# GNN kernel, two layers on 6250 nodes: six one-hot slots made ahead of the builds, the dense path's first tiles inside the end of phase one, 21 dense blocks

## The chip, the cores and the metric

The kernel runs on one core of one Trainium2 chip. The metric is the device time of one execution in microseconds. It has five engines that matter here: PE (matmul), DVE (vector), ACT (scalar), POOL (here it only issues indirect DMAs) and SP (issues the plain DMAs). Each runs its own list of instructions in order and waits on semaphores.

## What is computed

A graph with 6250 nodes (256 features, padded to 49 blocks of 128) and 200000 edges, sorted by destination. All in float32.

```python
# layer 0: sums, maxima and means of edge attributes (96 wide) by destination, then an MLP
out1 = segment_sum(edge_attr, dst)
out2 = where(cnt > 0, segment_max(edge_attr, dst), 0)
out3 = out1 / maximum(cnt, 1)
h  = relu(concat([x, out1, out2, out3, u]) @ W1 + b1) @ W2 + b2      # 608 -> 1024 -> 256
x1 = layernorm(x + h + x)
# layer 1: weighted sum of the neighbours' x1, then an MLP with layer norms
agg = segment_sum(x1[src] * edge_weight[:, None], dst) + epsilon * x1
h  = relu(LN(agg @ w1.T + b1)); h = relu(LN(h @ w2.T + b2))            # 256 -> 512 -> 256
y  = layernorm(x1 + h)
```

## The kernel before

Edges are cut into 49 steps of 4096 (8 groups of 128 x 4 columns). Nodes are cut into 49 blocks of 128.

**Phase one** (layer 0) runs 49 steps. In step s PE multiplies the edge attributes with one-hot matrices (`sums`, L741) and, for block m = s - 2, runs the first MLP (`hidden_of_x`, `hidden_of_edges`, `second`: L764, L796). DVE makes the next one-hot matrix (L1381), takes maxima over gathered attributes (L1524) and normalises the block (`norm0`), and ACT stores it to `x1_d` in DRAM. POOL gathers 8 pieces of attributes a step (L665). In the steps marked `dense` POOL also gathers the block's edge list (L672), which SP stores to `list_d`; `pipelined` runs these for steps below 22 = `DENSE`, the later steps without lists. The last two blocks have no step beside them: `last1(m)` for 47, then for 48.

**Phase two** (layer 1) has two ways to aggregate.

The *dense path* serves blocks 0 to `DENSE` - 1. For a block b DVE prepares its list (`prepare`: low and high part of the source number, weight; L1437 to L1442), PE turns these into PSUM (`pairs`, L856), and DVE makes one-hot slots from them (`make`, three operations, L1458 to L1462) in a ring of `OH_RING` slots. PE multiplies each slot (`build_piece`, two slots a piece; L871), ACT copies the result into the block's adjacency (L1115). That is pieces r = 0 to 3. Pieces r = 4 to 7 are the four quarters of x1 times adjacency over all 49 blocks (`sum_piece`, L885), and ACT copies the sum out. `READY` slots are made before the loop, `MADE` says how many in each piece. The second MLP of block b - 1 (`den`) is spread over the pieces of block b: on PE `first2` at r = 0 (L901), `turn_h2` at r = 2 (L907), `second2` at r = 4 (L913).

The *gathered path* serves blocks from `DENSE` on, that is the edge steps from `FIRST` = `DENSE` - 1 on. In a step s POOL gathers x1 rows of its edges from `x1_d` (L685, 32 gathers, four for each of the 8 buffers `gath`; they go in two halves, and a half's buffers are free when PE has multiplied that half of the step before, `msg_ps`). PE multiplies each half with DVE's weighted one-hot matrix (`messages`, a group of 32 records, L833), ACT copies, PE turns the step's messages at the start of the next (`turn_messages`, L844), DVE adds them into `acc`. The MLP of these blocks (`gat`) has its own places in the pieces, by j, the number of the piece within the step.

The loop of phase two goes by steps; `first_piece(s)` deals the `DENSE` x 8 pieces out evenly over the steps. `messages(s, 0)` comes after the step's third piece, `messages(s, 1)` after its last. POOL starts when all x1 rows are stored (`all_x1`). SP loads the second layer's weights (`load_second_layer`, `w1_in`) over the first layer's after the last `z_ps`, and PE, ACT and DVE wait for these weights before the loop. The arena (the ell and attribute buffers of phase one) is reused for the gather buffers and the first three ring slots; the slots after those lie in the first layer's weights. After the loop `last2` finishes the last blocks.

## Time and profile before

| | us |
|---|---|
| median of 3 runs | 2140.8 (2136.02 to 2142.55) |
| profiled execution, its own time | 2141.45 |
| its span, first to last instruction | 2139.6 |
| busy PE, DVE, POOL, ACT | 1946.3, 1610.4, 1530.4, 492.7 |
| granted PE clock, mean | 0.977 of 2.4 GHz |
| phase one ends (last x1 normalised) | 844.3 |
| phase two's last group of messages starts | 2099.05 |

How to read it: the profile is one execution. A busy share tells who could be the bound; who is, is told by the waits. In a timeline a row is a run of like instructions, its start and busy time, and in brackets the idle time of the engine before it and what ended that. PE records of a run overlap a little, so that what a run costs is read from its start to the next one's start. A float32 product has two records. "issue" is time in which the engine waited for nothing that the profile shows.

### The profile page before, as it was taken

Reading aid. Unit: us, or ns where it says so; the run is one execution under the profiler, and the core shown is the slowest. Engines: PE = TensorE matmul, PEld = TensorE weight load, DVE = VectorE, ACT = ScalarE, POOL = GpSimd, SP = SyncE. Lnnn points to the kernel's source line nnn. Section 1 sums busy time; section 2 is a strip of 40 time slices with the busy share of each in tenths; the row PEclk is TensorE's granted clock in tenths of the full one; section 3 lists DMA queues with packets and bytes.
Section 4 is the critical chain, followed back from the end, with each engine's and each line's share of the span. In section 5 each row is a group of like instructions: output and inputs, shape, how many; then the busy total and the mean of one; then the engine's idle time right before and its main releaser. Section 6 shows DMA issues by size and latency. Waiting matters only on the chain.

```text
span 2139.6 us, 48283 instructions
## 1 busy us (share of the span) xinstructions
PE 1946.3 (91%) x18352; PEld 1749.9 (82%) x18352; DVE 1610.4 (75%) x2720; ACT 492.7 (23%) x1412; POOL 1530.4 (72%) x1378
## 2 busy tenths in 40 slices
PE   1689999999999997899999999999999999999996
PEld 1578988889999997888888788887888888888884
DVE  7677877888888884677867787787777777787774
ACT  3111222222222221122222222222222222222221
POOL 4778778877878770777777777677667777676770
PEclk9999999999999999899999999999999999999998
DMA  5777677677878872333333333333333333333340
GB/s 183 246 234 236 224 246 248 232 256 248 266 243 262 255 246 70 102 105 103 106 104 106 109 110 107 99 105 106 98 99 101 104 103 106 92 105 95 104 105 14
DMA packets 197775, 325.28 MB, mean 152 GB/s; under 512 B 57660, under 2 KB 151985, under 8 KB 197630
## 3 DMA queue, kind: packets, MB, share of 16 engines
q0 software_dynamic: 75312, 205.57, 32.1%
q1 hardware_dynamic: 115004, 111.23, 16.2%
q10 hardware_dynamic: 7314, 6.50, 0.9%
q8 instruction: 96, 1.57, 0.3%
q14 instruction: 49, 0.40, 0.1%
HBM read 377.37 MB, written 14.34 MB: 183 GB/s over the span
## 4 chain that ended last, share of the span: by engine, by line
PE 62%; DVE 16%; POOL 6%; DVEq 6%; issue 5%; DMA 3%; ACT 2%; POOLq 0%; ACTq 0%
PE segB L885 17%; PE hidA L764 10%; PE hidB L764 9%; PE zb L796 7%; DVEq L1233 6%; POOL arena L685 5%; PE segA L833 4%; PE segA L741 3%; PE hidA L871 2%; PE hidB L871 2%; DVE arena L1524 2%; DMA arena<-attr_in,ell_idx 2%; PE maxb L913 2%; PE zb L901 2%; POOL arena L665 2%
## 5 line engine op out<-in xcount | busy, mean ns | idle before, releaser
L685 POOL DMA_INDIRECT arena<-x_d,src_t x896 | 917.2, 1024 | 368.1 <-issue 267.5
L665 POOL DMA_INDIRECT arena<-attr_in,ell_idx x392 | 552.4, 1409 | 148.2 <-issue 93.3
L885 PEld LDWEIGHTS segB<-by_node,x_sb 128*128 128x128 f32 x4312 | 491.4, 192 | 19.4 <-issue 12.5
L885 PE MATMUL segB<-by_node,x_sb 128*128 128x128 f32 x4312 | 497.9, 276 | 4.1 <-ACT by_node L1115 3.9
L1524 DVE TENSOR_TENSOR arena<-arena 128x3072 f32<-128x3072 f32 x98 | 250.6, 2557 | 44.9 <-DMA arena<-attr_in,ell_idx 41.2
L796 PE MATMUL zb<-first_layer,hT 128*128 128x256 f32 x784 | 180.4, 384 | 3.8 <-ACT hT L1055 3.8
L796 PEld LDWEIGHTS zb<-first_layer,hT 128*128 128x128 f32 x784 | 147.1, 193 | 22.7 <-issue 3.9
L871 PE MATMUL hidA<-arena 128*128 128x98 f32 x848 | 117.5, 283 | 25.8 <-DVE arena L1462 20.3
L871 PEld LDWEIGHTS hidA<-arena 128*128 128x128 f32 x848 | 107.3, 196 | 39.2 <-issue 20.9
L1115 ACT ACTIVATE by_node<-hidA 128x392 f32<-128x392 f32 x176 | 88.0, 500 | 196.4 <-PE hidA L871 196.3
L1427 DVE TENSOR_TENSOR arena<-arena,segA 128x320 f32 x28 | 13.7, 488 | 154.1 <-PE segA L844 153.9
L833 PE MATMUL segA<-arena,onehot 128*32 128x256 f32 x1792 | 118.2, 408 | 2.6 <-DMA arena<-x_d,src_t 2.6
L871 PE MATMUL hidB<-arena 128*128 128x98 f32 x848 | 115.5, 281 | 0.0
L871 PEld LDWEIGHTS hidB<-arena 128*128 128x128 f32 x848 | 106.6, 197 | 0.0
L1115 ACT ACTIVATE by_node<-hidB 128x392 f32<-128x392 f32 x176 | 88.1, 500 | 66.7 <-PE hidB L871 66.6
L764 PE MATMUL hidA<-xT_b,first_layer 128*128 128x128 f32 x784 | 100.7, 282 | 0.0
L741 PEld LDWEIGHTS segA<-arena,onehot 128*32 128x32 f32 x3136 | 67.5, 113 | 38.1 <-issue 19.6
L741 PE MATMUL segA<-arena,onehot 128*32 128x96 f32 x3136 | 79.1, 255 | 21.2 <-DMA arena<-attr_in 11.1
L764 PEld LDWEIGHTS hidA<-xT_b,first_layer 128*128 128x128 f32 x784 | 91.7, 192 | 7.0 <-issue 0.3
L833 PEld LDWEIGHTS segA<-arena,onehot 128*32 128x32 f32 x1792 | 56.0, 116 | 49.0 <-issue 20.3
L764 PE MATMUL hidB<-xT_b,first_layer 128*128 128x128 f32 x784 | 95.5, 275 | 0.0
L1055 ACT ACTIVATE hT<-hidA,bias 128x128 f32<-128x128 f32 x196 | 56.0, 368 | 162.3 <-PE hidA L764 158.0
(225 smaller groups left out, 3550.4 us busy)
## 6 DMA issues: line engine op xcount, KB each, us to landing
arena<-attr_in SPq DMA_DIRECT2D x98, 768.0 KB, 6.1
arena<-x_d,src_t POOLq DMA_INDIRECT x896
arena<-attr_in,ell_idx POOLq DMA_INDIRECT x392
xT_b<-xT_in SPq DMA_DIRECT2D x49, 128.0 KB
xn_b<-x_in SPq DMA_DIRECT2D x49, 128.0 KB
x_d<-x_sb ACTq DMA_DIRECT2D x49, 128.0 KB
y_out_d<-onehot SPq DMA_DIRECT2D x49, 128.0 KB
rinv_b<-rinv_d SPq DMA_DIRECT2D x49, 48.0 KB
```

The costliest lines, as they stand in the source:

```text
L665: pool.indirect_dma_start(ell[s.par][:, j * CHUNK * EF:(j + 1) * CHUNK * EF], None, t["attr"], bass.IndirectOffsetOnAxis(ap=ell_idx[s.par] ...
L685: pool.indirect_dma_start(gath[g][:, c, :], None, x1_d, bass.IndirectOffsetOnAxis(ap=src_t[s % 2][:, g * COLS + c:g * COLS + c + 1], axis= ...
L741: mm = pe.matmul(seg[0][g * WIN:(g + 1) * WIN, half * EF:(half + 1) * EF], onehot[s.par][:, half * 16 + g * COLS + c, :], attr[half][:, g ...
L764: mm = pe.matmul(hid[half][:, c * P:(c + 1) * P], w[:, h * P:(h + 1) * P], x, start=(first and c == 0 and n == 0), stop=(last and n == len ...
L796: mm = pe.matmul(zb[:, 0:D], hT[:, c, :], w0b[:, c, :], start=(c == 0), stop=(c == HC0 - 1))
L833: mm = pe.matmul(msgb[q * WIN:(q + 1) * WIN, 0:D], onehot[0][:, g * COLS + c, :], gath[g][:, c, :], start=(c == 0), stop=(c == COLS - 1))
L871: mm = pe.matmul(to[:, :, 2 * j:2 * j + 2], one[:, pair, :], place_of[:, pair, :], start=True, stop=True)
L885: mm = pe.matmul(aggb[:, k * P:(k + 1) * P], x1_sb[:, q, k * P:(k + 1) * P], adj[:, q, :], start=(q == order[0] and k == 0), stop=(q == or ...
L1055: relu = act.activation(hT[:, c, :], hid[half][:, q * P:(q + 1) * P], ACT.Relu, bias=bias0[:, c:c + 1])
L1115: act.activation(adj[:, :, n:n + 2 * FILL], adjb[f % 2][:, 0:BLOCKS * 2 * FILL] .rearrange("p (q n) -> p q n", q=BLOCKS), ACT.Copy).then_i ...
L1233: dve.drain()
L1524: tt(slots[:, :, 0:n * EF], slots[:, :, 0:n * EF], slots[:, :, n * EF:2 * n * EF], ALU.max)
```

## The change

- `DENSE` goes from 22 to 21 and `FIRST` with it from 21 to 20. Lists are gathered in phase one for `LISTS` = 24 blocks.
- The first step of the gathered path does only its second half (`halves_before` counts this), and the last group of the last step, all padding, isn't gathered.
- The ring has six slots; the first layer's tile grows by 1344 elements a partition for the sixth. `READY` is 6, `MADE` is (1, 1, 0, 0, 1, 2, 2, 1).
- `last1s` on PE puts `pairs(0)` between the last two blocks. `last1s` on DVE puts `prepare(0)` before the normalisation of block 47, slots 0 and 1 before that of block 48, and slots 2 to 5 behind it. SP loads the first two lists in `last1`.
- Each user of the second layer's weights waits for them at its first use. `sum_piece` waits for all x1 at its first.
- The dense MLP moves back by one piece from `turn_h2` on. `store_y` of a dense block is issued at r = 1 of the block after next.
- In PSUM `pairs` uses `segB` and `hidB`, the builds use `wide` and `misc`, the sums `hidA`.

```diff
@@ -53,14 +53,15 @@
 W0_PIECES = D // P + 3 + 2 + 1
-DENSE = 22
+DENSE = 21
+LISTS = DENSE + DENSE % 2 + 2
 FIRST = DENSE - 1
 FILL = 4
-OH_RING = 5
-MADE = (1, 2, 1, 0, 1, 1, 1, 1)
-READY = 4
+OH_RING = 6
+MADE = (1, 1, 0, 0, 1, 2, 2, 1)
+READY = 6
 SPAN = 3 * P
@@ -120,7 +121,7 @@
         step(at(n), at(n - 2) if n >= 2 else None, True)
-    for lo, hi, dense in ((2, DENSE // 2, True), (DENSE // 2, STEPS // 2, False)):
+    for lo, hi, dense in ((2, LISTS // 2, True), (LISTS // 2, STEPS // 2, False)):
         with eng.Fori(lo, hi) as it:
@@ -133,6 +134,11 @@
+def halves_before(s, half):
+
+    return max((s - FIRST) * 2 + half - 1, 0)
+
+
 def made_before(k):
@@ -174,7 +180,9 @@
-        first_layer = sb("first_layer", [P, (KC + 3 + KC) * HID0 + D])
+        W0_COLS = (KC + 3 + KC) * HID0 + D
+        W_COLS = W0_COLS + 1344
+        first_layer = sb("first_layer", [P, W_COLS])
@@ -185,7 +193,7 @@
         ident = sb("ident", [P, P])
-        ones = sb("ones", [P, P])
+        ones = sb("ones", [P, 8])
         iota_f = sb("iota_f", [P, WIDE])
@@ -273,7 +281,7 @@
         acc = [piece(KC * SPAN).rearrange("p (c n) -> p c n", c=KC) for j in range(2)]
-        taken[0], end2 = 0, (KC + 3 + KC) * HID0 + D
+        taken[0], end2 = 0, W_COLS
@@ -283,7 +291,7 @@
         g1c, be1c = (later(HC1) for _ in range(2))
-        ring += [ring_slot(later(PAIR)) for j in range(2)]
+        ring += [ring_slot(later(PAIR)) for j in range(3)]
         assert len(ring) == OH_RING
@@ -363,7 +371,7 @@
-        msgb, aggb, adjb, pairb = seg[0], seg[1], hid, [wide, misc]
+        msgb, aggb, adjb, pairb = seg[0], hid[0], [wide, misc], [seg[1], hid[1]]
@@ -384,7 +392,7 @@
                   stats_d, mv_d, std_d, rstd_d)
-        list_d = nc.dram_tensor("list_d", [DENSE, P, SLOTS * 2], I32).ap()
+        list_d = nc.dram_tensor("list_d", [LISTS, P, SLOTS * 2], I32).ap()
@@ -509,6 +517,12 @@
                 load_x(m)
+                if not m.last():
+                    for j in range(2):
+                        sp.wait_ge(list_in[j], LISTS // 2 * 16)
+                        sp.wait_ge(list_out[j], (LISTS // 2 - 1) * 16)
+                    load_list(0)
+                    load_list(1)
@@ -549,7 +563,7 @@
                 i = s - FIRST
-                wait(sp, msg_ps, (i - 1) * 2)
+                wait(sp, msg_ps, halves_before(s - 1, 0))
                 wait(sp, wonehot_ready, i - 1)
@@ -573,25 +587,20 @@
                         store_y(gat, s - 3 - DENSE, s - 3)
-                    if r == 7 and b >= 1:
-                        store_y(den, b - 1, b - 1)
+                    if r == 1 and b >= 2:
+                        store_y(den, b - 2, b - 2)
-                for j in range(2):
-                    store_list(at(DENSE - 2 + j))
-                for j in range(2):
-                    sp.wait_ge(list_out[j], DENSE // 2 * 16)
                 sp.wait_ge(onehot_ready, STEPS)
                 edges(FIRST)
-                load_list(0)
-                load_list(1)
                 sp.wait_ge(z_ps, BLOCKS)
                     phase2(s)
+                store_y(den, DENSE - 2, DENSE - 2)
                 store_y(gat, STEPS - 3 - DENSE, STEPS - 3)
@@ -653,7 +662,7 @@
-                wait(pool, list_in[s.par], s.uses * 16 if dense else DENSE // 2 * 16)
+                wait(pool, list_in[s.par], s.uses * 16 if dense else LISTS // 2 * 16)
                 wait(pool, ell_used, s.i - 1)
@@ -677,10 +686,10 @@
                 pool.wait_ge(edge_in[s % 2], i // 2 * 48 + 48)
-                for half in range(2):
-
-                    last_row = wait_for_bound(msg_ps, i * 2 - 1 + half, NP - 1)
-                    for g in range(half * 4, half * 4 + 4):
+                for half in range(1 if i == 0 else 0, 2):
+
+                    last_row = wait_for_bound(msg_ps, i * 2 - 2 + half, NP - 1)
+                    for g in range(half * 4, min(half * 4 + 4, GROUPS - (s == STEPS - 1))):
                         for c in range(COLS):
@@ -817,16 +826,22 @@
+            def last1s(m, n):
+                last1(m)
+                pairs(0)
+                last1(n)
+
             def messages(s, half):
                 i = s - FIRST
-                if half == 0:
+                if half == 0 or i == 0:
                     pe.wait_ge(wonehot_ready, i + 1)
                     wait(pe, msg_added, i)
-                else:
-                    pe.wait_ge(msg_copied, i * 2 + 1)
+                if half == 1:
+                    wait(pe, msg_copied, halves_before(s, 1))
                 for g in range(half * 4, half * 4 + 4):
-                    pe.wait_ge(gath_in[g], i * 16 * COLS + 16 * COLS)
+                    if s < STEPS - 1 or g < GROUPS - 1:
+                        pe.wait_ge(gath_in[g], (i + half) * 16 * COLS)
                 for c in range(COLS):
@@ -838,11 +853,12 @@
                 pe.wait_ge(select1_ready, i + 1)
-                pe.wait_ge(msg_copied, i * 2 + 2)
+                pe.wait_ge(msg_copied, halves_before(s + 1, 0))
+                lo = 1 if i == 0 else 0
                 for k in range(KC):
-                    for half in range(2):
+                    for half in range(lo, 2):
                         mm = pe.matmul(msgb[:, k * WIDE:(k + 1) * WIDE], msg_nat[half][:, k * P:(k + 1) * P],
-                                       select[s % 2][:, half, :], start=(half == 0), stop=(half == 1))
+                                       select[s % 2][:, half, :], start=(half == lo), stop=(half == 1))
                 mm.then_inc(msgT_ps, 1)
@@ -850,6 +866,8 @@
                 pe.wait_ge(prep_ready, b + 1)
+                if b == 0:
+                    pe.wait_ge(seg_added, STEPS)
                 wait(pe, ring_ready, (b - 1) * PIECES)
@@ -874,6 +892,8 @@
+                if b == 0 and r == 0:
+                    pe.wait_ge(x1_ready, BLOCKS)
                 order = [(b + 1 + q) % BLOCKS for q in range(BLOCKS)]
@@ -896,6 +916,8 @@
                 pe.wait_ge(c.agg_ready, n + 1)
+                if n == 0:
+                    pe.wait_ge(w1_in, 16 * 8)
                 wait(pe, c.out_var, n)
@@ -960,9 +982,9 @@
                         first2(den, b - 1)
-                    if r == 2 and b >= 1:
+                    if r == 3 and b >= 1:
                         turn_h2(den, b - 1)
-                    if r == 4 and b >= 1:
+                    if r == 5 and b >= 1:
                         second2(den, b - 1)
@@ -971,7 +993,8 @@
                     if j == 2:
-                        messages(s, 0)
+                        if s > FIRST:
+                            messages(s, 0)
                         if m >= DENSE:
@@ -995,10 +1018,7 @@
             with pe.If(is_fast(pe)):
-                pipelined(pe, phase1, each(last1))
-                pairs(0)
-                pe.wait_ge(w1_in, 16 * 8)
-                pe.wait_ge(x1_ready, BLOCKS)
+                pipelined(pe, phase1, last1s)
                 for s in range(FIRST, STEPS):
@@ -1088,7 +1108,7 @@
                 i = s - FIRST
-                act.wait_ge(msg_ps, i * 2 + half + 1)
+                act.wait_ge(msg_ps, halves_before(s, half) + 1)
@@ -1096,6 +1116,8 @@
                 act.wait_ge(c.h1T_ps, n + 1)
+                if n == 0:
+                    act.wait_ge(w1_in, 16 * 8)
                 wait(act, c.h2_ps, n)
@@ -1146,19 +1168,19 @@
                         relu_turned(gat, m - 1 - DENSE)
-                    if r == 3 and b >= 1:
+                    if r == 4 and b >= 1:
                         relu_turned(den, b - 1)
                         keep_sums(b)
-                    if j == 2:
+                    if j == 2 and s > FIRST:
                         copy_messages(s, 0)
                         deviation2(den, b - 1, den.h1_var, den.h1_std)
-                    if r == 5 and b >= 1:
+                    if r == 6 and b >= 1:
                         deviation2(den, b - 1, den.out_var, den.out_std)
-                    if r == 6 and b >= 1:
+                    if r == 7 and b >= 1:
                         deviation2(den, b - 1, den.y_var, den.y_std)
@@ -1208,7 +1230,6 @@
                 pipelined(act, phase1, each(lambda m: block0(m, True)))
-                act.wait_ge(w1_in, 16 * 8)
                 for s in range(FIRST, STEPS):
@@ -1322,7 +1343,7 @@
-            ts(bad[0:1, 5:6], start[0:1, DENSE:DENSE + 1], float(FIRST * STEP), None, ALU.is_lt)
+            ts(bad[0:1, 5:6], start[0:1, DENSE:DENSE + 1], float(FIRST * STEP + STEP // 2), None, ALU.is_lt)
@@ -1386,7 +1407,7 @@
                 dve.wait_ge(edge_in[s % 2], i // 2 * 48 + 48)
-                wait(dve, msg_ps, i * 2)
+                wait(dve, msg_ps, halves_before(s, 0))
                 tt(dloc[:, :].rearrange("p (g c) -> p g c", c=COLS),
@@ -1482,6 +1503,8 @@
                 dve.wait_ge(c.h1_ps, n + 1)
+                if n == 0:
+                    dve.wait_ge(w1_in, 16 * 8)
                 wait(dve, c.h1T_ps, n)
@@ -1636,18 +1659,13 @@
-            def last1(m):
-                mean(m, True)
-
-                norm0(m)
-
             def phase2(s):
                         hidden_moments(den, b - 1)
-                    if r == 5 and b >= 1:
+                    if r == 6 and b >= 1:
                         out_moments(den, b - 1)
@@ -1667,9 +1685,9 @@
                         hidden_normed(den, b - 1)
-                    if r == 5 and b >= 1:
+                    if r == 6 and b >= 1:
                         out_normed(den, b - 1, b - 1)
-                    if r == 6 and b >= 1:
+                    if r == 7 and b >= 1:
                         y_normed(den, b - 1)
@@ -1705,6 +1723,18 @@
+            def last1s(m, n):
+                mean(m, True)
+                prepare(0)
+                norm0(m)
+                mean(n, True)
+                dve.wait_ge(seg_ps, 2 * STEPS)
+                make(0)
+                make(1)
+                norm0(n)
+                for j in range(2, READY):
+                    make(j)
+
             def edge_by_edge(k, from_ps, to, add):
@@ -1731,13 +1761,9 @@
                 window_matrix(at(0))
-                pipelined(dve, phase1, each(last1))
+                pipelined(dve, phase1, last1s)
                 for j in range(2):
                     dve.memset(acc[j], 0.0)
-                prepare(0)
-                dve.wait_ge(w1_in, 16 * 8)
-                for n in range(READY):
-                    make(n)
                 for s in range(FIRST, STEPS):
```

## Rows read from the trace of the kernel before

**Rows 1.** Page, busy time: us (share of the span) and instructions of an engine.

```profile
PE 1946.3 (91%) x18352; PEld 1749.9 (82%) x18352; DVE 1610.4 (75%) x2720; ACT 492.7 (23%) x1412; POOL 1530.4 (72%) x1378
```

**Rows 2.** Table by stretches: busy of each engine, granted clock, DMA share, GB/s.

```profile
950.00:1500.00 550.00, 518.98 (x4499) 455.39 (x4497) 421.96 (x729) 134.52 (x341) 417.51 (x408) 0.98 0.37 106
```

**Rows 3.** Page, costliest groups: busy and mean ns, idle before and what ended it.

```profile
L685 POOL DMA_INDIRECT arena<-x_d,src_t x896 | 917.2, 1024 | 368.1 <-issue 267.5
```

**Rows 4.** Waits, 850 to 2140 us: waiter, releaser, total us, times, longest.

```profile
POOL arena L685 <- issue: 267.5, 868, 1.6
...
POOL arena L685 <- PE segA L833: 48.4, 27, 6.9
...
PE maxb L907 <- DVE chunk_max L1493: 25.6, 16, 1.9
...
PE hidA L871 <- DVE arena L1462: 20.3, 11, 6.9
...
PE segA L833 <- DMA arena<-x_d,src_t: 2.6, 2, 2.2
```

**Rows 5.** Timeline of POOL: start, us, engine, line, instruction, idle before and releaser.

```profile
849.85 1.00 POOL L685 DMA_INDIRECT arena<-x_d,src_t  x1 [52.19 <-DMA x_d<-x_sb]
...
975.18 1.00 POOL L685 DMA_INDIRECT arena<-x_d,src_t  x1 [0.30 <-issue]
...
2082.05 1.00 POOL L685 DMA_INDIRECT arena<-x_d,src_t  x1 [0.30 <-issue]
```

**Rows 6.** Timeline of PE between the phases.

```profile
838.42 3.62 PE L796 MATMUL zb<-first_layer,hT 128*128 128x256 f32 x16
...
854.52 2.00 PE L871 MATMUL hidA<-arena 128*128 128x98 f32 x8 [6.85 <-DVE arena L1462]
...
884.69 16.34 PE L885 MATMUL segB<-by_node,x_sb 128*128 128x128 f32 x144 [0.59 <-ACT by_node L1115]
```

**Rows 7.** Timeline of DVE between the phases.

```profile
842.08 0.42 DVE L1567 TENSOR_TENSOR z<-zb,x2b 128x256 f32<-128x256 f32 x1 [10.47 <-PE zb L796]
...
844.38 1.50 DVE L1736 MEMSET arena<- 128x768 f32 x2
...
851.22 0.97 DVE L1458 TENSOR_TENSOR arena<-wide,col_of 128x784 f32<-128x784 f32 x1 [4.51 <-DMA first_layer<-be_in]
...
854.29 0.96 DVE L1458 TENSOR_TENSOR arena<-wide,col_of 128x784 f32<-128x784 f32 x1
...
866.54 0.18 DVE L1437 TENSOR_SCALAR low_i<-lists 128x64 int32<-128x64 int32 x1
...
867.63 0.19 DVE L1390 TENSOR_TENSOR dloc<-dst_t,base_f 128x32 f32<-128x32 int32 x1
...
870.58 0.97 DVE L1458 TENSOR_TENSOR arena<-wide,col_of 128x784 f32<-128x784 f32 x1 [0.16 <-issue]
```

**Rows 8.** Timeline of PE in phase two.

```profile
978.18 3.42 PE L833 MATMUL segA<-arena,onehot 128*32 128x256 f32 x32 [2.24 <-DMA arena<-x_d,src_t]
...
1974.89 5.62 PE L885 MATMUL segB<-by_node,x_sb 128*128 128x128 f32 x48
1980.35 1.25 PE L844 MATMUL segA<-select,xT_b 128*128 128x160 f32 x8
...
1989.19 1.03 PE L871 MATMUL hidA<-arena 128*128 128x98 f32 x8
...
1990.96 1.10 PE L871 MATMUL hidA<-arena 128*128 128x98 f32 x8
...
2099.05 1.93 PE L833 MATMUL segA<-arena,onehot 128*32 128x256 f32 x32
```

**Rows 9.** Timeline of DVE in phase one: one-hot matrices of steps 4, 25, 48.

```profile
105.11 1.23 DVE L1381 TENSOR_TENSOR onehot<-dloc,iota_f 128x1024 f32<-128x1024 f32 x1
...
449.60 1.23 DVE L1381 TENSOR_TENSOR onehot<-dloc,iota_f 128x1024 f32<-128x1024 f32 x1 [0.15 <-issue]
...
789.16 1.23 DVE L1381 TENSOR_TENSOR onehot<-dloc,iota_f 128x1024 f32<-128x1024 f32 x1
```

## Prediction

> **What bounds the kernel now.** I read the page's busy times first, then the table by stretches, then the waits, then the timelines around the end of phase one. PE is busy 91% of the span and POOL 72% [rows 1]; in a stretch of phase two that excludes both ends PE is busy 519 of 550 us, POOL 418, DVE 422 [rows 2]. POOL's share understates it: of its 896 gathers each takes 1.024 us, and 0.30 us of issue, not counted as busy, stands before each [rows 3, 4], so 418 busy means some 96% occupied. The waits then say which of the two is late: POOL stood 48.4 us for a message group of PE (L833, which frees its gather buffers), PE stood 2.6 us for a gather [rows 4]. So PE sets the end of phase two and POOL follows close behind it. As a check: from the first gather at 849.85 to the end of the last at 2083.05 are 1233.2 us [rows 5]; less 48.4 of waiting that is 1184.8 for 896, 1.322 us each.
>
> Between the phases neither is busy: PE ends phase one with the run at 838.42, DVE makes its first one-hot slot from 851.22 on, after a 4.51 us wait for the second layer's weights, and block 0's first sum starts at 884.69 [rows 6, 7].
>
> **The change, part by part.**
>
> *One dense block fewer on PE.* A block costs PE four sum quarters, three of 5.46 us (1974.89 to 1980.35) and a longer one of 5.9 (52 for 48 records): 22.3; eight slots of 1.78 (1989.19 to 1990.96): 14.2; its pairs 0.5. Sum 37.0. The 49 second-layer evaluations stay 49. Added between block 0's first sum and the last message group: 56 groups instead of 54 before that point, at 1.9 (3.7 us), and one more turning of messages, 1.1 (run at 1980.35) [rows 8]. Before, that stretch was 2099.05 - 884.69 = 1214.4 us of wall [rows 6, 8]. My list of its work at full rate (22 sums 491, 168 slots 299, 54 groups 101, 27 turnings 29, pairs 10, second layers some 184) comes to 1114, so 9% is waits, issue gaps and slow clock. After: 1214.4 - 37.0 + 3.7 + 1.1, and 3 for the 9% on what left: 1179.5 us, if PE loses as much per work as now.
>
> *Half a step and a step more on POOL.* 29 steps of 32 gathers, less the first half (16) and the last group (4): 908 for 896. 12 x 1.322 = 15.9 us more. POOL alone takes 908 x 1.322 = 1200.4 us.
>
> *Two more list steps in phase one* (24 for 22, since the lists are now counted up to an even loop bound). The one-hot matrices of phase one come every (449.60 - 105.11)/21 = 16.40 us while lists are gathered and every (789.16 - 449.60)/23 = 14.76 us afterwards [rows 9]. 2 x 1.64 = 3.3 us later for everything behind. Bounds 0 and 7 (twice that: the last of these steps are uneven). These steps are on the path, since nothing else fills them.
>
> *pairs(0) between the last two blocks on PE:* 0.5 to 0.7 us on PE's path. prepare(0) and make(0), make(1) on DVE lie in its idle 10.47 us ahead of the last normalisation [rows 7]: 1.1 + 2 x 3.07 = 7.2 us, free; had the wait not been there the last x1 and all gathers would start by that much later. The list loads on SP pass no one: SP has nothing else to issue there.
>
> *The start of phase two.* All in times of before; 4.0 us (3.3 + 0.7) are added at the end. PE builds slots 0 and 1 at once after 842. DVE is through with x1 at 844.3 and makes slots 2 to 5 by 856.7 at 3.07 each; the two clears of 1.5 us end at 858.2, slot 6 at 861.3, then prepare(1), 1.1, at 862.4. PE has pairs(1) behind slot 3, so it stands from 852 to about 863: the wait that takes the place of the old one. Then pairs(1), and slots 4 to 7, the first one or two at half clock (2.00 us for a run of eight that otherwise takes 1.03 [rows 6, 8]); DVE has slot 7 by 868.4, after weighting, 2.95 [rows 7]. Block 0's sums start at about 874, not 884.7: 10.7 earlier, bounds 872 (all at full clock) and 880 (all four slots at half). With the 4.0: 878. The removed wait for the weights is part of this gain; the weights are due only at block 1's start and long landed. The first gather is still behind the last x1 store: 849.85 + 4.0 = 853.9.
>
> *Six slots, the moved second layer.* These touch PE's idle: 25.6 us for the hidden normalisation ahead of L907 and 20.3 for a slot (L1462) [rows 4]. The turning moves one piece back, from r = 2 to 3, so that the normalisation has a piece of 3.6 us more; six slots and the order (1,1,0,0,1,2,2,1) leave only two to be made while a block is built. Worth between 0 and 45 us to PE alone. Against it: DVE waits for PE's second product until after sum quarter r = 5, then has five slots and the last normalisations left, about 24 us, and enters the next block some 5 us behind PE: pairs(b + 1) may stall it 1 to 3 us a block, 20 to 60 us in all. I take the two as near even to somewhat better. New places in PSUM, the smaller ones tile and the skipped last group on PE cost nothing: each use still has the same two or more runs between it and its reader.
>
> **The two sums.** PE: 878 + 1179.5 = 2057.5 at its last message group. POOL: 853.9 + 1200.4 = 2054.3, landing 2.0 later (the gather of 975.18 ended at 976.18, the group that waited for it began at 978.18 [rows 5, 8]): 2056.3. They agree to 1 us, so after the change POOL is the bound and PE has what the six slots save as slack. From the start of the last group to the end are 2139.6 - 2099.05 = 40.5 us, whose chain the change doesn't touch. That makes a span of 2098; where two chains of equal length meet 57 times each is sometimes late, as POOL was for 48.4 us when PE was 1 us per group slower; I add 3. Span 2101, and 1.85 for what lies around it (2141.45 - 2139.6): 2103. The profiled run is 0.65 us above the median of the three, so no correction. That is 38 us or 1.8% less than now.
>
> **Rivals.**
> (a) PE stays the bound because DVE's lag at pairs(b + 1) costs more than the six slots save: 20 blocks at 1 us net are 20 us: 2057.5 + 20, span 2118, time 2120. For it: DVE is busy 77% of phase two [rows 2] and gets more to do late in a block. Against: the gains at L907 and L1462 are of the same size. 0.17.
> (b) The gain is given back by half: POOL's waits for PE don't belong to PE's slower pace but to uneven pieces, and half of them (24 us) stay on top of 2101, together with a start at 880 and 7 us in phase one: 2135. Time within 0.3% of now. 0.05.
> (c) Slower: the gathers are the bound today and their waits are the handshake itself, one buffer of each half being refilled only after its group. Then all 48.4 us stay, and 15.9 + 3.3 + 0.7 come on top: 2139.6 + 19.9 + 1.85 = 2161. It decides where more than 28 of the 48.4 us survive. Against: the waits are put down to PE's L833, and PE waited only 2.6 us for gathers; a bound chain makes others wait. 0.05.
> (d) Slower through the clock: where PE waited 2.24 us for a gather, at 978.18, the group then ran 3.42 us, not 1.93, at half clock. If nearly each of the 57 groups now waits like that, 57 x 1.7 = 97 us of PE work is added to a PE path of about 2011 (overhead down to 5%): last group at 2108, time 2150. It decides from 1.6 us a group on. Against: it stops itself, because a slowed PE no longer waits. 0.03.
> The Trainium skill (TensorE: Matmul & The Clock Gate, section "HAM oscillation — how this bites in real kernels") tells of this as a rule against such a change: an array that waits for a transfer at every tile keeps falling to half rate, and pays at every tile. By that rule (d) would be the result; the trace agrees for the single group at 978.18 and shows no series of them.
>
> **How the numbers follow.** Forecast 0.70 at 2103; (a) 0.17, (b) 0.05, (c) 0.05, (d) 0.03. Low end: no cost in phase one (-3.3), no added waits (-3), gathers at 1.305 for part of the 908 (-5): 2092. High end: (a) with DVE's lag 1.3 us a block, 2127. Something over 0.3%, about 6 us, is what a measurement of this kernel tells from no change. Faster: forecast and (a), 0.87. Same: (b), 0.05. Slower: (c) and (d), 0.08.
>
> **What would show it.** In the profile after: first gather near 854, block 0's first sum near 878; PE's wait for gathers grown from 2.6 to tens of us and POOL's for L833 fallen from 48.4 to under 10, with 908 gathers ending near 2054; the chain of the end mostly POOL. Rival (a) shows as PE waiting at the pairs (L856) for DVE's weight; (d) as a granted clock under 0.95 in phase two. Wrong from the start would be a first gather later than 860, or a tail longer than 40 us because PE comes to it cold.

## The result

The changed kernel takes 2107.4 us (median of 4 runs, 2104.24 to 2110.12) against 2139.14 for the kernel before on the same chip (2136.02 to 2142.55): a ratio of 0.9851, 95% interval 0.9828 to 0.9873, or 32 us less. The prediction said 2103 (2092 to 2127). The profiled execution took 2106.25 us, its span is 2104.4. Lines have moved: gathers L685 are L694, messages L833 are L848, sums L885 are L905, builds L871 are L889, `pairs` L856 is L874, `first2` L901 is L923, `turn_h2` L907 is L929, the last step of a slot L1462 is L1483.

Page of the changed kernel: span, busy times, granted clock in 40 slices, the chain that ended last by engine, the group of the gathers (as [rows 1, 3]).

```profile
span 2104.4 us, 47667 instructions
## 1 busy us (share of the span) xinstructions
PE 1900.8 (90%) x18054; PEld 1710.7 (81%) x18054; DVE 1589.9 (76%) x2700; ACT 484.7 (23%) x1396; POOL 1542.0 (73%) x1392
...
PEclk9789999999999999899999999999999999999998
...
PE 49%; POOL 27%; issue 11%; DVE 8%; DVEq 3%; DMA 2%; ACT 1%; POOLq 0%; ACTq 0%
...
L694 POOL DMA_INDIRECT arena<-x_d,src_t x908 | 926.0, 1020 | 329.9 <-issue 272.0
```

POOL holds 27% of the chain. The same line on the page of before has 6% for it:

```profile
PE 62%; DVE 16%; POOL 6%; DVEq 6%; issue 5%; DMA 3%; ACT 2%; POOLq 0%; ACTq 0%
```

Now the waits of PE and of POOL from 850 us on (as [rows 4]): who waited for whom, total us, times, longest.

```profile
PE segA L848 <- DMA arena<-x_d,src_t: 40.5, 16, 7.3
PE zb L923 <- DVE agg_in L1494: 16.0, 11, 2.5
PE hidB L874 <- DVE weight L1463: 10.7, 2, 9.6
PE wide L889 <- ACT by_node L1137: 10.2, 17, 1.5
...
PE maxb L929 <- DVE chunk_max L1516: 1.2, 1, 1.2
...
POOL arena L694 <- PE segA L848: 4.6, 15, 0.3
```

The two places are exchanged. PE waits 40.5 us for gathers where it waited 2.6, POOL 4.6 us for PE where it waited 48.4. PE's wait for the hidden normalisation at `turn_h2` went from 25.6 to 1.2, and for slots (L1483) PE has no row left. One wait has grown: 16.0 us for DVE's input of the second layer (`agg_in`) at `first2`, L923, where it was 1.0 at L901 before.

The start of phase two, timelines of PE and POOL (as [rows 5, 6]):

```profile
866.55 0.48 PE L874 MATMUL hidB<-ident,low 128*64 128x64 f32 x4 [9.63 <-DVE weight L1463]
...
877.17 10.96 PE L905 MATMUL hidA<-by_node,x_sb 128*128 128x128 f32 x96 [0.68 <-ACT by_node L1137]
...
854.33 0.99 POOL L694 DMA_INDIRECT arena<-x_d,src_t  x1 [53.30 <-DMA x_d<-x_sb]
```

The end, timelines of PE (two groups of messages) and POOL (as [rows 5, 8]):

```profile
1980.26 3.62 PE L848 MATMUL segA<-arena,onehot 128*32 128x256 f32 x32 [2.57 <-DMA arena<-x_d,src_t]
...
2063.55 1.93 PE L848 MATMUL segA<-arena,onehot 128*32 128x256 f32 x32
...
2055.91 1.00 POOL L694 DMA_INDIRECT arena<-x_d,src_t  x1 [0.30 <-issue]
```

First gather 854.33, first sum 877.17, last gather through at 2056.91, last group 2063.55. From the last group to the end are 40.9 us, 40.5 before. The last group to wait for a gather began at 1980.26, and ran 3.62 us where others take 1.93. In the 83 us after it PE waits for no gather any more.

### The profile page after: what moved, and what is told of

Same layout as the page of the kernel before. It is cut to its first block, busy times and chain, and to the rows that moved or that the text cites. A ratio compares the mean times of both kernels' runs of the same rounds, so it can differ in the third digit from the quotient of the medians.

```text
span 2104.4 us, 47667 instructions
## 1 busy us (share of the span) xinstructions
PE 1900.8 (90%) x18054; PEld 1710.7 (81%) x18054; DVE 1589.9 (76%) x2700; ACT 484.7 (23%) x1396; POOL 1542.0 (73%) x1392
## 4 chain that ended last, share of the span: by engine, by line
PE 49%; POOL 27%; issue 11%; DVE 8%; DVEq 3%; DMA 2%; ACT 1%; POOLq 0%; ACTq 0%
POOL arena L694 26%; PE hidA L773 11%; PE hidB L773 10%; PE zb L805 8%; PE hidA L905 7%; PE segA L750 3%; DVEq L1254 3%; PE segA L848 2%; PE segB L762 1%; PE wide L889 1%; PE misc L889 1%; DMA arena<-x_d,src_t 1%; PE maxb L935 1%; POOL arena L674 1%; DVE arena L1547 1%
## 5 line engine op out<-in xcount | busy, mean ns | idle before, releaser
L694 POOL DMA_INDIRECT arena<-x_d,src_t x908 | 926.0, 1020 | 329.9 <-issue 272.0
L905 PEld LDWEIGHTS hidA<-by_node,x_sb 128*128 128x128 f32 x4116 | 469.1, 192 | 18.3 <-issue 15.6
L905 PE MATMUL hidA<-by_node,x_sb 128*128 128x128 f32 x4116 | 475.6, 276 | 1.1 <-ACT by_node L1137 0.7
L848 PE MATMUL segA<-arena,onehot 128*32 128x256 f32 x1824 | 122.9, 414 | 40.5 <-DMA arena<-x_d,src_t 40.5
L848 PEld LDWEIGHTS segA<-arena,onehot 128*32 128x32 f32 x1824 | 60.8, 116 | 83.9 <-issue 56.6
L1137 ACT ACTIVATE by_node<-wide 128x392 f32<-128x392 f32 x168 | 83.7, 498 | 190.4 <-PE wide L889 189.2
L889 PEld LDWEIGHTS wide<-arena 128*128 128x128 f32 x672 | 85.6, 196 | 18.5 <-issue 17.3
L750 PE MATMUL segA<-arena,onehot 128*32 128x96 f32 x3136 | 79.1, 255 | 23.5 <-DVE onehot L1402 11.9
L750 PEld LDWEIGHTS segA<-arena,onehot 128*32 128x32 f32 x3136 | 67.5, 114 | 40.2 <-issue 20.0
L1137 ACT ACTIVATE by_node<-misc 128x392 f32<-128x392 f32 x168 | 83.8, 499 | 61.1 <-PE misc L889 60.7
L889 PE MATMUL wide<-arena 128*128 128x98 f32 x672 | 91.4, 280 | 5.7 <-ACT by_node L1137 5.7
L889 PE MATMUL wide<-first_layer 128*128 128x98 f32 x672 | 91.5, 280 | 4.4 <-ACT by_node L1137 4.4
L1114 ACT ACTIVATE xT_b<-segA 128x256 f32<-128x256 f32 x57 | 21.8, 383 | 308.9 <-PE segA L848 308.9
```

Source lines behind the costliest of these rows:

```text
L694: pool.indirect_dma_start(gath[g][:, c, :], None, x1_d, bass.IndirectOffsetOnAxis(ap=src_t[s % 2][:, g * COLS + c:g * COLS + c + 1], axis= ...
L750: mm = pe.matmul(seg[0][g * WIN:(g + 1) * WIN, half * EF:(half + 1) * EF], onehot[s.par][:, half * 16 + g * COLS + c, :], attr[half][:, g ...
L848: mm = pe.matmul(msgb[q * WIN:(q + 1) * WIN, 0:D], onehot[0][:, g * COLS + c, :], gath[g][:, c, :], start=(c == 0), stop=(c == COLS - 1))
L889: mm = pe.matmul(to[:, :, 2 * j:2 * j + 2], one[:, pair, :], place_of[:, pair, :], start=True, stop=True)
L905: mm = pe.matmul(aggb[:, k * P:(k + 1) * P], x1_sb[:, q, k * P:(k + 1) * P], adj[:, q, :], start=(q == order[0] and k == 0), stop=(q == or ...
L1137: act.activation(adj[:, :, n:n + 2 * FILL], adjb[f % 2][:, 0:BLOCKS * 2 * FILL] .rearrange("p (q n) -> p q n", q=BLOCKS), ACT.Copy).then_i ...
```

## The experiments

Two theories were set against each other. **G:** at 21 blocks the gathers carry phase two; PE has slack that gains and losses of its own disappear in. **P:** PE sets the end as before, and its gains and losses count in full. All times are medians, with the ratio to the kernel before from the same chip and its 95% interval. Differences between kernels are those of the medians; by the ratios they come out 3 to 5 us lower wherever the changed kernel is the one compared with, and no conclusion turns on that. None of these kernels leaves work out.

### One block more, one block less

```diff
-DENSE = 21
+DENSE = 22
```

> The changed kernel with 22 dense blocks instead of 21 (FIRST 21, 24 lists as in it), all else of the change kept. 876 gathers instead of 908. Theory G (the gathers carry phase two of the changed kernel, PE stands 40.5 us for them and runs slow after each wait): POOL would be through at about 2012, so PE sets the end; its work grows by 37.0 - 3 = 34 us, but the waits of 40.5 and the slow stretches behind them (10 waits with a group of 3.0 to 3.6 us) go: last group near 2042 to 2050 instead of 2063.6, time 2085 to 2095. Theory P (PE still sets the end in the changed kernel and its waits for gathers are covered by nothing): 34 us more, time 2141.

Measured: 2078.5 us, 0.9703 (0.9680 to 0.9726). Page, waits and the last group of this kernel:

```profile
span 2075.8 us, 48201 instructions
...
PE 60%; DVE 21%; DVEq 9%; issue 4%; DMA 3%; POOL 2%; ACT 1%; POOLq 0%; ACTq 0%
...
PE zb L929 <- DVE z L1516: 12.0, 8, 4.9
PE hidB L874 <- DVE weight L1463: 11.8, 3, 9.6
PE wide L889 <- ACT by_node L1137: 9.8, 18, 1.1
...
POOL arena L694 <- PE segA L848: 4.9, 10, 1.0
...
2034.93 1.93 PE L848 MATMUL segA<-arena,onehot 128*32 128x256 f32 x32
```

PE never waits for a gather here: the last one was through at 2016.09, 19 us ahead of the last group. The POOL share of the chain is 2%, and the time is 29 us below the changed kernel although PE has 32 us more work (37.0 for the block, less two groups and a turning). It is also 6.5 us below the range that G gave; how much PE would gain was underestimated here too. P is out, and so is the count of 21: the change's other parts make PE so much faster that the block moved off it was moved too far.

```diff
-DENSE = 21
+DENSE = 20
```

> The changed kernel with 20 dense blocks (FIRST 19, 22 lists). 940 gathers instead of 908, and two list steps fewer in phase one. Theory G: 32 x 1.32 = 42 us more of gathers, 3.3 less in phase one: 2107 + 39 = 2146, PE waits for gathers well over 80 us. Theory P: PE has 34 us less to do: 2070.

Measured: 2138.48 us, 0.9972 (0.9952 to 0.9992): 31 us more than the changed kernel, with less work on PE, and 7.5 less than the 2146 expected. Its wait for gathers, first and last gather, last group:

```profile
PE segA L848 <- DMA arena<-x_d,src_t: 84.0, 21, 8.0
...
854.88 0.99 POOL L694 DMA_INDIRECT arena<-x_d,src_t  x1 [53.15 <-DMA x_d<-x_sb]
...
2091.88 1.00 POOL L694 DMA_INDIRECT arena<-x_d,src_t  x1 [0.30 <-issue]
...
2096.86 1.93 PE L848 MATMUL segA<-arena,onehot 128*32 128x256 f32 x32
```

PE's wait has doubled to 84.0. From first to last gather's end are 1238.0 us for 940, against 1202.6 for 908: 35.4 more, where 42 were expected. The gathers got a little shorter (1012 ns in the mean for 1020), and the last group follows 4.0 us behind the last gather, not 6.6. The 3.3 us for two list steps less didn't show either: the first gather is at 854.88, for 854.33 with two more. G holds, at 1.1 us for each gather added.

### More gathers without less work on PE

```diff
 def halves_before(s, half):
-    return max((s - FIRST) * 2 + half - 1, 0)
+    return max((s - FIRST) * 2 + half, 0)
...
-                for half in range(1 if i == 0 else 0, 2):
+                for half in range(2):
...
-                    for g in range(half * 4, min(half * 4 + 4, GROUPS - (s == STEPS - 1))):
+                    for g in range(half * 4, half * 4 + 4):
```

(and PE and ACT do the first half too)

> The changed kernel (21 dense blocks) with a whole first step (its first half gathered and multiplied too) and with the last group gathered: 928 gathers instead of 908. G: 20 x 1.32 = 26 us more, 2131 to 2134, and PE's wait for gathers grows to 60 us. P: one group and half a turning more, 2.4 us: 2110.

Measured: 2133.46 us, 0.9956 (0.9941 to 0.9971); 26.1 more than the changed kernel for 20 gathers, and PE's wait for gathers 62.0. That is what G said, 1.3 us each (1.1 by the ratios). The half step and the skipped last group are worth 26 us of the change.

### The start of phase two

```diff
-                prepare(0)
                 norm0(m)
                 mean(n, True)
-                dve.wait_ge(seg_ps, 2 * STEPS)
-                make(0)
-                make(1)
                 norm0(n)
-                for j in range(2, READY):
+                prepare(0)
+                dve.wait_ge(seg_ps, 2 * STEPS)
+                for j in range(READY):
                     make(j)
```

(and PE has `pairs(0)` behind the last block too)

> The changed kernel with pairs(0), prepare(0) and all six slots put behind the last two blocks of phase one again. PE's first sum comes some 9 to 12 us later (888 instead of 877.2); the first gather 0.7 us earlier. G: PE has slack until the last waits for gathers, and loses only what isn't given back: 2106 to 2110. P: 2117 to 2119.

Measured: 2105.14 us, 0.9825 (0.9802 to 0.9848), 2 us less; the intervals overlap. The first sum of this kernel:

```profile
887.41 2.81 PE L905 MATMUL hidA<-by_node,x_sb 128*128 128x128 f32 x23 [0.68 <-ACT by_node L1137]
```

It is 10.2 us later than in the changed kernel, and the time is the same. PE's wait for gathers fell from 40.5 to 37.0. The 10 us that the prediction read from the start are real on PE and worth nothing at 21 blocks.

With 22 blocks, where PE sets the end, the wait of 9.63 us at `pairs(1)` (first row of the start above) was taken away:

```diff
                 make(1)
+                for j in range(2):
+                    dve.memset(acc[j], 0.0)
                 norm0(n)
-                for j in range(2, READY):
+                make(2)
+                make(3)
+                prepare(1)
+                for j in range(4, READY):
                     make(j)
```

> As the changed kernel with 22 dense blocks (2078.5), but prepare(1) right after slot 3 and the two clears of acc ahead of the last normalisation. PE's 9.6 us at pairs(1) go, and the slow clock behind: PE's first sum at about 867 to 870 instead of 877.6. PE sets the end at 22 blocks: 2069 to 2072. If the gathers set it after all: 2078.

Measured: 2079.76 us, 0.9715 (0.9690 to 0.9739): no gain. Two of its PE rows at the start and one in the tail:

```profile
868.04 1.93 PE L889 MATMUL wide<-arena 128*128 128x98 f32 x8 [3.99 <-DVE arena L1483]
...
872.36 12.85 PE L905 MATMUL hidA<-by_node,x_sb 128*128 128x128 f32 x113 [0.68 <-ACT by_node L1137]
...
2043.53 3.78 PE L935 MATMUL maxb<-first_layer,hT 128*128 128x256 f32 x8 [1.28 <-ACT hT L1123]
```

The wait is gone, but the last four slots come one by one, the eighth behind the weighting of the messages: PE waits four times, 7.7 us together, the longest time 3.99, and the two runs behind that one take 1.93 and 1.92 us, not 1.06. The first sum is 27.2 us behind the last x1 (845.13), against 30.2 in the other (877.56 behind 847.37): 3 us. Now PE waits 3.0 us for gathers where it waited for none, so that POOL is close behind. The last group was 1.9 us earlier, and then the tail, 43.5 us for 40.9, gave it back: the second product at 2043.53 ran 3.78 us, for 2.00 of its like in the changed kernel. The step of my expectation that failed is the slots of the same block, which DVE makes one after the other whatever comes first.

### Five slots

```diff
-OH_RING = 6
-MADE = (1, 1, 0, 0, 1, 2, 2, 1)
-READY = 6
+OH_RING = 5
+MADE = (1, 2, 1, 0, 1, 1, 1, 1)
+READY = 4
```

> The changed kernel with the ring of the kernel before: five slots, READY 4, MADE (1,2,1,0,1,1,1,1). If the gathers carry phase two (G), the idle of PE for slots (20 to 30 us as before, at L1483) is taken from its 40.5 us of waiting for gathers: 2107 to 2117. If PE sets the end (P): all of it comes on top, 2127 to 2140.

Measured at 21 blocks: 2117.57 us, 0.9881 (0.9856 to 0.9906), 10 more, at the upper end of what G gave. PE's waits:

```profile
PE wide L889 <- DVE arena L1483: 22.7, 11, 4.1
PE wide L889 <- DVE first_layer L1483: 15.0, 11, 4.1
...
PE segA L848 <- DMA arena<-x_d,src_t: 9.7, 7, 4.7
```

The same edit with `DENSE` = 22:

> As the changed kernel with 22 dense blocks (2078.5), but five slots, READY 4 and the old MADE. At 21 blocks this cost 10 us, with 30 us of PE's waits for gathers gone for it. At 22 all of it comes on top: 35 to 45 us (37.7 waited at L1483 in that run and slow clock behind the longer ones), 2114 to 2124. If PE's waits for slots were only moved gather waits: 2089.

Measured at 22 blocks: 2133.03 us, 0.9957 (0.9939 to 0.9975), 54.5 more than with six slots, 9 above the upper end of what was expected. Its waits, and one of PE's rows:

```profile
PE wide L889 <- DVE arena L1483: 19.6, 18, 3.9
PE wide L889 <- DVE first_layer L1483: 17.9, 11, 4.3
...
POOL arena L694 <- PE segA L848: 56.1, 26, 8.3
...
1541.62 1.96 PE L889 MATMUL wide<-first_layer 128*128 128x98 f32 x8 [4.28 <-DVE first_layer L1483]
```

Nearly the same waits for slots, 37.7 and 37.5 us, cost 10 us where PE has slack, with the gather waits down from 40.5 to 9.7, and 54.5 where it has none. (The profiled executions are 50.0 apart, since this one was among the fastest of its kernel.) What lies beyond the waits can be read from the stretch between first sum and last group, with six slots and with five (length, then busy time of PE, PEld, DVE, ACT, POOL, granted clock):

```profile
878.00:2034.90 1156.90, 1124.66 (x9957) 1002.00 (x9955) 905.66 (x1566) 286.29 (x726) 872.98 (x858) 1.00 0.37 106
...
874.00:2085.50 1211.50, 1149.13 (x9958) 1022.59 (x9957) 906.53 (x1569) 285.85 (x726) 876.18 (x861) 0.98 0.36 101
```

The stretch is 54.6 us longer: PE is idle 30.1 us more (62.4 for 32.2), and the same matmuls take 24.5 us more at a lower granted clock, 0.98 for 1.00. The last row above shows one such place: a run of eight that begins behind a wait of 4.28 takes 1.96 us, not 1.06.

And the six slots alone, in the kernel before:

```diff
-OH_RING = 5
-MADE = (1, 2, 1, 0, 1, 1, 1, 1)
-READY = 4
+OH_RING = 6
+MADE = (1, 1, 0, 0, 1, 2, 2, 1)
+READY = 6
```

> The kernel before (22 dense blocks, PE the bound) with six slots, READY 6 and MADE (1,1,0,0,1,2,2,1), all six made at its old place behind phase one, the MLP at its old pieces. If the slots were what PE lacked (20.3 + 11.8 us waited at L1462, 50 us of 63 between the kernel before and the changed one with 22 blocks): 20 to 30 us faster, ratio 0.986 to 0.991. If the six slots only pay with the moved MLP (rival (a), DVE late in a block): within 6 us of before.

Measured: 2115.59 us, 0.987 (0.9844 to 0.9897), 26 us less than before. Its waits on the lines of before:

```profile
PE hidA L871 <- DVE arena L1462: 8.0, 2, 7.6
PE maxb L907 <- DVE chunk_max L1493: 5.7, 8, 1.2
...
POOL arena L685 <- PE segA L833: 20.4, 16, 4.6
```

Both rows shrank, 20.3 to 8.0 and 25.6 to 5.7. I take it that with slots ready DVE comes to the normalisation earlier as well; this was not traced. The ring and its order alone bring 26 of the 32 us of the whole change.

### The dense MLP at its old pieces

```diff
-                    if r == 3 and b >= 1:
+                    if r == 2 and b >= 1:
                         turn_h2(den, b - 1)
-                    if r == 5 and b >= 1:
+                    if r == 4 and b >= 1:
                         second2(den, b - 1)
```

(and ACT, DVE and SP alike)

> The changed kernel (21 dense blocks) with the dense MLP's steps at their old pieces on PE, ACT and DVE, and its store at r = 7 again. PE's idle ahead of the turning of the hidden layer (25.6 us before, 1.2 after) comes back. Theory G (the gathers carry phase two at 21 blocks): most is taken from the 40.5 us of waiting for gathers: 2107 to 2113. Theory P (PE's own work adds up): 2107 + 24 = 2131.

Measured at 21 blocks: 2108.52 us, 0.9838 (0.9813 to 0.9862), 1.1 more (by the ratios 3 less), so no difference. PE's waits:

```profile
PE segA L847 <- DMA arena<-x_d,src_t: 23.5, 7, 5.6
...
PE maxb L928 <- DVE chunk_max L1515: 5.5, 7, 1.2
```

The same edit with `DENSE` = 22:

> As the changed kernel with 22 dense blocks (2078.5), but the dense MLP at its old pieces. Here PE never waits for a gather, so nothing can take the cost in: theory G+P (two chains, PE's is the longer at 22 blocks) says 15 to 25 us more, 2094 to 2104. If the moved MLP is worth nothing by itself: 2079.

Measured at 22 blocks: 2101.4 us, 0.9816 (0.9788 to 0.9845), 22.9 more than with the MLP moved. Waits of PE and of POOL:

```profile
PE zb L922 <- DVE agg_in L1493: 13.8, 11, 3.1
...
PE maxb L928 <- DVE chunk_max L1515: 5.7, 9, 1.2
...
POOL arena L693 <- PE segA L847: 24.5, 22, 4.3
```

One edit, worth 1 us or 23 us by which chain is the longer. At 21 blocks the gather waits took it in (23.5 for 40.5). The row at L928 isn't the 25.6 of before, since the slots are there now. The 22.9 are spread over several lines (PE for `agg_in` 13.8 where it was 6.6, POOL for its buffers 24.5 where it was 4.9), and I didn't trace them further.

### List steps of phase one

```diff
-LISTS = DENSE + DENSE % 2 + 2
+LISTS = 32
```

> The changed kernel with 32 list steps in phase one instead of 24, nothing else. If a list step costs what the prediction read from the one-hot matrices (1.64 us each): the first gather 13 us later, time 2107 + 13 = 2120. If the uneven steps of the earlier part had another cause (the start, the DMA state): no change, 2107.

Measured: 2117.61 us, 0.9885 (0.9858 to 0.9912), 10.2 more. The first gather:

```profile
865.17 1.00 POOL L694 DMA_INDIRECT arena<-x_d,src_t  x1 [53.06 <-DMA x_d<-x_sb]
```

That is 10.84 us later than in the changed kernel for 8 list steps: 1.36 each. The mechanism holds: list steps are on the path. The price is less sure. Seven kernels with 24 list steps and the same work up to the last x1 have their first gather between 852.00 and 855.73, and against these a step costs 1.2 to 1.6 us, so that 1.64 isn't refuted.

### A version that beats both

22 blocks, `prepare(1)` early, and the list gathers of blocks 22 and 23, which nobody reads, left to `DENSE`:

```diff
-                pipelined(pool, phase1, lambda m, n: None)
+                pipelined(pool, phase1, lambda m, n: None, DENSE)
```

(`pipelined` takes the bound as an argument, and SP waits for 22 lists)

> As the one with prepare(1) early, and the list gathers stop at 22 blocks (two list steps fewer in phase one, the stores still run to step 23). By the price of 1.64 us a list step: 3.3 us less than that kernel, 2066 to 2069. If those steps cost nothing: the same.

Measured: 2072.87 us (2071.08 to 2076.86), 0.9673 (0.9651 to 0.9695): 68 us less than before, 35 less than the changed kernel, but 4 above the upper end of what was expected. Against the one with `prepare(1)` early the intervals still touch, and in the profiled executions the two first gathers are 1.1 us apart (849.97 and 851.11). That the list steps give 2 to 3 us fits; 7, the difference of the medians, is more than they explain. With 20 blocks two list steps less gave nothing that could be seen, so the part of this edit isn't settled.

## Why the prediction was right, and where it was not

- **The time:** 2103 against 2107.4, in the range; 38 us forecast, 32 measured.
- **POOL's sum** held. First gather 853.9 forecast, 854.33 measured; last gather through at 2054.3, measured 2056.91; waits of POOL under 10, measured 4.6; a gather costs (1202.6 - 4.6) / 908 = 1.319 us, forecast 1.322. The full first step shows that it counts: 20 gathers, 26 us.
- **The start:** PE stood at `pairs(1)` for 9.63 us where 11 were forecast, first sum 877.17 for 878. Right in the terms that the rows show. But its 10.7 us were worth nothing at 21 blocks (late start: 2105.14), as follows from POOL being the bound; the prediction listed them only in PE's sum.
- **PE's sum failed.** The step is "I take the two as near even to somewhat better": six slots and the moved MLP (0 to 45 us gained) against DVE's lag at `pairs(b + 1)` (20 to 60 us lost). The kernel with 22 blocks shows PE's stretch free of gathers: 2034.93 - 877.56 = 1157.4 us, with work at full rate of about 1115 by the prediction's list (54 groups, 22 blocks): 4% lost where it was 9%. So the term was 100 - 42 = 58 us gained, above the 45 given as its upper bound. Apart from the 9.63 us at `pairs(1)`, PE's waits at L874 in the changed kernel are some 2 us in all, not 20 to 60. What the 58 are is read from the same stretch of the kernel before, beside the one with 22 blocks shown above:

```profile
885.00:2099.00 1214.00, 1147.90 (x9962) 1014.89 (x9960) 906.95 (x1569) 286.64 (x727) 890.01 (x870) 0.99 0.36 102
```

PE's idle time fell by 34 us (66.1 to 32.2), and nearly the same number of matmuls took 23 us less, 1124.66 for 1147.90. The prediction priced the rows of waiting and not the slow work behind them. Its two rows weren't the right ones either: 6.9 of the 20.3 us for slots are the wait at 854.52 [rows 6], which it had counted in the start, and this row it left out:

```profile
PE hidA L871 <- DVE first_layer L1462: 11.8, 7, 3.2
```

- **What hid this error.** By PE's stretch with 22 blocks, PE's path at 21 blocks would without gathers have its last group 32 us before 2034.9, near 2003, not at 2057.5. The agreement of the two sums to 1 us was false. The time came out since POOL's chain was the longer one and its sum was right: an error of 54 us in PE's sum had no effect because it lay below. On PE's side that is luck; an error of that size the other way would have missed the range.
- **"Two chains of equal length meet 57 times":** I added 3 us. The measured lag of the last group behind the last gather is 6.6 us instead of 2.0, in which PE works off what it is late by. Right size, and the cause is like it only in part: the two chains aren't of equal length. That PE is late by its uneven pieces and slow work behind waits is my reading, not a test.
- **Rival (a)** fell at 21 and 22 blocks with six slots. DVE's lag shows at another place, `agg_in` at L923 (16.0 us at 21 blocks, 6.6 at 22). With five slots, DVE is the one PE waits for, 37.5 us at the slots.
- **Rivals (b) and (c)** fell: 4.6 of the 48.4 us of POOL's waits were left. They were PE's lateness, not the handshake.
- **Rival (d)** was there in part: 9 of the 57 groups, all behind a wait for a gather, ran between 2.56 and 3.64 us instead of 1.93, and the granted clock of the stretch from 950 to 1500 us is 0.98 still, as in [rows 2]. The kernel before has 8 of 56 at 2.76 to 3.57 us, only one of them behind a gather and the others behind runs that had waited for a slot or a normalisation; with 22 blocks there are none. So the slow groups changed their cause more than their number. The Trainium skill's rule (TensorE: Matmul & The Clock Gate, section "HAM oscillation — how this bites in real kernels"), by which an array that waits for a transfer at every tile pays at every tile, is borne out here in the 9 groups and not tested in full, since 16 of the 57 groups waited and 7 of these ran at full rate. At 20 blocks PE waited 84.0 us, 18 of its groups were slow and the mean clock was 0.954, and the time still went by the gathers. As the prediction said, it stops itself.
- **Sums of the rivals.** (b) counts 3.3 us of phase one twice and should read 2133, not 2135. (c) keeps the 16 us by which the last group of before trails the last gather (2083.05 to 2099.05); with the gathers as the bound it comes to 2147, not 2161. (d) takes 1.7 us a group where the row of 3.42 gives 1.5, and comes to 2139, not 2150, which is no slower than before. The sign "a tail longer than 40 us" couldn't tell anything, as the kernel before has 40.5.
- **Where the gain comes from,** by the chain of kernels, medians (by the ratios each differs by up to 3 us): six slots alone -26 (2115.6); the early start, the half step, the padding group and the PSUM places on top -14 (2101.4, 22 blocks, MLP at its old pieces); the MLP moved -23 (2078.5); the 22nd block off PE +29 (2107.4). The shares depend on the order. The -14 wasn't taken apart, and 21 blocks alone in the kernel before weren't run.

## What to carry to other kernels

When work is moved from the engine that is late to one that is nearly late, and the same change also removes the first one's waits, each alone may be right and both together too much: size the waits first, then balance. An edit's worth is no number of its own; the moved MLP was worth 1 us or 23, the ring of six 10 or 54.5, by which chain was the longer. So measure each part at the balance point that you mean to keep, and measure the balance (here one constant, 20, 21, 22) last and again.

## What was not expected of the hardware

- Waits cost more than their rows where nothing takes them in: with 37.5 us of waits for slots the stretch was 54.6 us longer, 24.5 of them the same matmuls at a lower granted clock. Rows behind such waits run near half rate (1.96 us for 1.06, 3.62 for 1.93).
- The tail after the last group has 40.5 to 40.9 us in the kernels before, after and with 22 blocks, and 43.5 in the one with `prepare(1)` early, where the product that runs in 2.00 us elsewhere took 3.78. The other kernels have 40.3 to 42.8, so that a tail of the same instructions isn't a constant.
- The end of phase one moves by some 4 us between kernels with the same phase one (last x1 normalised at 845.88 in the one with the MLP at its old pieces, 848.24 in the changed kernel, 849.71 in the one with the full first step), so that a single profile doesn't settle an edit of 3 us there.
